# Segment sums of a Mamba-2 block split into a rounded and a remaining product, with new instruction lists

**Trace summary.** The page is one execution under the profiler, slowest core; times in us unless marked ns, Lnnn a source line. Parts: engine busy times, 40 slices in busy tenths (PEclk is TensorE's granted clock), DMA queues, the critical chain, the costliest instruction groups (busy, mean ns, idle before and its releaser), DMA issues.

```text
span 103.1 us, 1994 instructions; the slowest of 8 cores (102.1 to 103.1 us)
## 1 busy us (share of the span) xinstructions
PE 91.8 (89%) x570; PEld 78.3 (76%) x570; DVE 82.9 (80%) x276; ACT 58.5 (57%) x137; POOL 62.2 (60%) x102
## 2 busy tenths in 40 slices
PE   3467698999999999999969999899999989999990
PEld 1340694878886869966648998798899979999990
DVE  5799999956999997994581679589669989998961
ACT  5101643937666890066669725685937968846600
POOL 5047798640053599999769970832956628588600
DMA  2889897100000000000000000000000000000101
GB/s 60 135 275 269 277 287 285 34 0 0 0 0 0 10 3 0 0 3 0 0 0 6 0 0 0 0 6 0 0 0 0 6 3 0 0 0 0 54 3 51
DMA packets 3742, 4.56 MB, mean 44 GB/s; under 512 B 402, under 2 KB 3091, under 8 KB 3476
## 3 DMA queue, kind: packets, MB, share of 16 engines
q1 hardware_dynamic: 3588, 4.30, 15.1%
q10 hardware_dynamic: 144, 0.13, 0.4%
HBM read 4.17 MB, written 0.26 MB: 43 GB/s over the span
## 4 chain that ended last, share of the span: by engine, by line
PE 63%; DVE 18%; POOL 7%; issue 6%; ACT 4%; DVEq 0%; POOLq 0%
PE bank L234 57%; POOL rstd L1159 3%; DVE stats L811 2%; DVE bank L973 1%; POOL Ddiag L1189 1%; PE bank L331 1%; DVE cv L852 1%; DVE yt L979 1%; DVE cent L827 1%; DVE h L841 1%; PE bank L271 1%; POOL var_e L1156 1%; DVE H L786 1%; DVE mv L816 1%; PE bank L446 1%
## 5 line engine op out<-in xcount | busy, mean ns | idle before, releaser
L1284 POOL TENSOR_TENSOR late<-late,tbc 128x512 f32<-128x512 f32 x12 | 15.5, 1288 | 8.3 <-DVE tbc L1090 7.9
L234 PE MATMUL bank<-w_hi,wexp_hi 128*128 128x256 f32 x64 | 19.0, 297 | 0.0
L234 PE MATMUL bank<-w_lo,wexp_hi 128*128 128x256 f32 x64 | 18.0, 281 | 0.1
L234 PE MATMUL bank<-w_hi,wexp_lo 128*128 128x256 f32 x64 | 17.9, 279 | 0.0
L762 ACT ACTIVATE bank<-bank,b1e_half 128x256 f32<-128x256 f32 x30 | 11.9, 442 | 2.5 <-PE bank L234 2.3
L1075 DVE SCALAR_TENSOR_TENSOR late<-bank,vec,combB 128x256 f32<-128x256 f32 x30 | 12.8, 476 | 0.2 <-issue 0.2
L234 PEld LDWEIGHTS bank<-w_lo,wexp_hi 128*128 128x128 f32 x64 | 12.0, 188 | 0.3 <-DVE w_lo L1016 0.3
L234 PEld LDWEIGHTS bank<-w_hi,wexp_hi 128*128 128x128 f32 x64 | 12.1, 188 | 0.2
L234 PEld LDWEIGHTS bank<-w_hi,wexp_lo 128*128 128x128 f32 x64 | 12.1, 188 | 0.0
L1159 POOL TENSOR_TENSOR rstd<-var_e,minus_half 128x2 f32<-128x2 f32 x14 | 10.0, 714 | 1.2
L852 DVE SCALAR_TENSOR_TENSOR cv<-bank,convh,cv 128x256 f32<-128x256 f32 x24 | 10.4, 474 | 0.1
(11 more groups left out here) (210 smaller groups left out, 244.1 us busy)
## 6 DMA issues: line engine op xcount, KB each, us to landing
late<-in_moe_w1T SPq DMA_DIRECT2D x2, 1024.0 KB, 10.4
xin<-in_xin SPq DMA_DIRECT2D x4, 128.0 KB, 4.2
wp<-in_in_projT SPq DMA_DIRECT2D x1, 322.0 KB, 5.2
wmod<-in_wmod SPq DMA_DIRECT2D x1, 256.0 KB, 7.2
w1m<-in_mlp_w1T SPq DMA_DIRECT2D x1, 256.0 KB, 10.1
w2m<-in_mlp_w2T SPq DMA_DIRECT2D x1, 256.0 KB, 9.9
wmod<-in_wmod ACTq DMA_DIRECT2D x1, 128.0 KB, 2.5
wout<-in_out_projT SPq DMA_DIRECT2D x1, 128.0 KB, 9.7
```

What stands on the lines that cost most here:

```text
L234: mm = lambda o, l, r, start, stop: pe.matmul(o, l, r, start=start, stop=stop, skip_group_check=True)
L1284: tt(acc[:, m_, :, :], acc[:, m_, :, :], gg[:, n % RG, :, :], ALU.add).then_inc(S["acc_added"], 1)
```

**Starting point.**

| what | value |
|---|---|
| median of 3 executions | 105.17 us (104.93 to 105.53) |
| profiled execution, its own time | 104.8 us |
| span of its slowest core, the one profiled | 103.1 us (cores 102.1 to 103.1) |
| TensorE matmul, busy | 91.8 us, 89% |
| VectorE, busy | 82.9 us, 80% |
| ScalarE, busy | 58.5 us, 57% |
| GpSimd, busy | 62.2 us, 60% |
| granted TensorE clock | 1.0 on all cores |
| chain that ended last | PE 63%, DVE 18%, POOL 7%, issue 6%, ACT 4% |

**Task.**

```python
# per sequence: LayerNorm, modulation, Mamba-2, MLP, LayerNorm, mixture of 8 experts (top 2)
def step(h, inp):
    x_t, dt_t, B_t, C_t = inp
    dA = jnp.exp(dt_t * A)
    h = h * dA[:, :, None, None] + (dt_t[:, :, None] * x_t)[..., None] * B_t[:, None, None, :]
    y = jnp.einsum('bhpn,bn->bhp', h, C_t)
    return (h, y)
...
out = out + eo * comb[..., e:e + 1]      # experts, eo = (a * sigmoid(b)) @ Wo + bo
```

**Modification.**

`a` is split into `a_hi`, rounded to float32r by ScalarE (`ahi`), and the remainder `a_lo`, by GpSimd (`alo`). GpSimd builds the rounded operand `m1a` from `a_hi`; ScalarE builds the remaining operand `m1l`, four activations of 128x128 a chunk (`mlo`). TensorE does two float32r products with `after_r`, a float32r copy of the mask (`aft`), added in one bank. `m1a` and `m1l` hold two chunks and are used again for the second unit; `Wt`, which shared the memory of `m1a`, has its own buffer of two chunks. Some semaphores are merged. The lists of all four engines are new: three of five `warm` steps are gone, the first four `hi` steps stand earlier, and `gelus 1`, which stood before `v 2`, stands after it.

```diff
-        m1a = sb("m1a", [P, MU, CU, NH, P]); Wt = m1a
+        a_hi = sb("a_hi", [P, MU, CU, NH], F32R); a_lo = sb("a_lo", [P, MU, CU, NH])
+        m1a = sb("m1a", [P, CU, NH, P], F32R); m1l = sb("m1l", [P, CU, NH, P], F32R); Wt = sb("Wt", [P, CU, NH, P])
...
             def seg(n, bank):
                 pe.wait_ge(S["m1a_ready"], n + 1)
                 t = take(pe, bank, ("seg", n), ("W_ready", n + 1))
-                mm(t[:, :], after[:, :], m1a[:, n // CU, n % CU, :, :].rearrange("p h t -> p (h t)"), True, True).then_inc(S["seg_ps"], 1)
+                m_, c = divmod(n, CU)
+                pe.wait_ge(S["m1l_ready"], n + 1)
+                mm(t[:, :], after_r[:, :], m1a[:, c, :, :].rearrange("p h t -> p (h t)"), True, False)
+                mm(t[:, :], after_r[:, :], m1l[:, c, :, :].rearrange("p h t -> p (h t)"), False, True).then_inc(S["seg_ps"], 1)
...
+            def ahi(m_):                                            # ScalarE
+                act.wait_ge(S["a_ready"], group(PU + m_) + 1)
+                f(a_hi[:, m_, :, :], a[:, dchunks(PU + m_), :], ACT.Copy).then_inc(S["a_hi_ready"], 1)
+            def aft(u):
+                act.wait_ge(S["masks_ready"], 1)
+                f(after_r[:, :], after[:, :], ACT.Copy)
+            def mlo(n):
+                m_, c = divmod(n, CU)
+                act.wait_ge(S["masks_ready"], 1)
+                act.wait_ge(S["a_lo_ready"], m_ + 1)
+                if m_:
+                    act.wait_ge(S["seg_ps"], n - CU + 1)
+                for hh in range(NH):
+                    m = f(m1l[:, c, hh, :], upto[:, :], ACT.Copy, scale=a_lo[:, m_, c, hh:hh + 1])
+                m.then_inc(S["m1l_ready"], 1)
...
             def m1a_(n):                                            # GpSimd
                 u, c = PU + n // CU, n % CU
-                pool.wait_ge(S["a_ready"], group(u) + 1)
-                tt(m1a[:, u - PU, c, :, :], bcast(upto[:, :], 1, [P, NH, P]), bcast(a[:, FIRST.index(u) * CU + c, :], 2, [P, NH, P]), ALU.mult)\
+                pool.wait_ge(S["a_hi_ready"], u - PU + 1)
+                if n >= CU:
+                    pool.wait_ge(S["seg_ps"], n - CU + 1)
+                tt(m1a[:, c, :, :], bcast(upto[:, :], 1, [P, NH, P]), bcast(a_hi[:, u - PU, c, :].bitcast(F32), 2, [P, NH, P]), ALU.mult)\
                     .then_inc(S["m1a_ready"], 1)
+            def alo(m_):
+                pool.wait_ge(S["a_hi_ready"], m_ + 1)
+                tt(a_lo[:, m_, :, :], a[:, dchunks(PU + m_), :], a_hi[:, m_, :, :].bitcast(F32), ALU.subtract).then_inc(S["a_lo_ready"], 1)
...
             def wt(n):                                              # VectorE
+                if m_:
+                    dve.wait_ge(S["yi_ps"], m_)
...
 ORDER = {    # the new lists, cut to the stretch of the segment sums
     "tensor":
+        ... convx 3 0, z 2 3, seg 0 6, g 2 7, btm 1 2, xtm 0 4, convy 3 1, suf 0 2, st 0 7, xtm 1 2, z 3 6, seg 1 4, H0 0 2,
+        intra 2 5, inter 2 2, st 1 3, convp 3 1, yzT 2 4, op 2 2, cum 3 4, btm 3 3, seg 2 0, xtm 3 5, g 3 1, seg 3 6, n2T 2 4, st 2 5,
+        hid 0 1, hid 1 2, hid 2 0, hid 3 3, mlp 2 7, inter 3 3, intra 3 5, n4T 2 0, warm 0 4, warm 1 7, logit 2 6, ...
     "scalar":
+        ... mlo 0, xtanh 0, convp 1, ecs 2, decay 0, btm 1, xtanh 1, tap3 3, ahi 1, dec 0, mlo 1, z 2, decay 1, hi 4, hi 5,
+        hi 6, z 3, xtanh 3, mlo 2, squares 2, yzT 2, convp 3, btm 3, mlo 3, decay 2, ecs 3, hi 7, v 2, gelus 1,
+        gelu 0, gelu 1, gelu 2, gelu 3, exps 1, decay 3, w 2, ...
```

More of the change, by code:

```diff
@@ L41 @@
 wo_loaded wexp0_loaded wexp1_loaded masks_filled
-masks_ready silu_c_ready silu_row_ready moda_ps modb_ps moda_read modb_read gain_chain ga_ready conv_ps
-convh_ready taps_ready c_tanh half_ready zeros_ready A_exp A_ready wout_ready w2m_ready wo_ready rows_made Ddiag_ready
-b1h_ready pick_ready combT_zero wexp_hi_ready wexp_lo_ready xa_mv xa_rstd xa_cent h_ready h_mv
+masks_ready silu_c_ready silu_row_ready moda_ps modb_ps moda_read gain_chain ga_ready conv_ps
+convh_ready taps_ready c_tanh zeros_ready A_ready wout_ready w2m_ready wo_ready rows_made Ddiag_ready
+pick_ready combT_zero wexp_hi_ready wexp_lo_ready xa_mv xa_rstd xa_cent h_ready h_mv
 h_rstd h_shift n1_ready n1T_ps u_ready halo_ready dt_ps dt_read nab_ready dt_chain ew_ready a_ready behind_pair behind_ready xv_ps yv_ps
 tap3_ready conv_tap pc_ps pc_read x_tanh z_ps z_tanh xs_silu b_silu c_silu z_silu xtm_ps btm_ps btm_ready suf_ps
-dec_ready dw_ready xdep_ready H0_ps H_ready cum_ps ecs_ready g_ps gm_ready m1a_ready seg_ps L_ready W_ready xdt_ready
+dec_ready dw_ready xdep_ready H0_ps H_ready cum_ps ecs_ready g_ps gm_ready m1a_ready m1l_ready a_hi_ready a_lo_ready seg_ps L_ready W_ready xdt_ready
 xde_ready yi_ps st_ps Hd_ready int_ps yt_ready y_ready yz_ready ssq_ready y_rstd yzT_ps yzT_ready op_ps x2_ready
@@ L59 @@
     "tensor": """
[L60 to L69, removed]
@@ L70 @@
-        combB 5 1, combB 6 6, gates 10 7, gates 11 1, values 10 5, values 11 2, values 12 4, values 13 3, gates
-        12 5, values 14 7, bias 2 0, combB 7 6, gates 13 2, end 2 6, gates 14 6, gates 15 4, values 15 2, bias 3
-        0, end 3 7, direct 14 7, direct 15 4
+        moda 0 2, rowp 0 3, tapw 0 2, n1T 1 3, modb 0 1, n1T 2 4, dtp 1 7, dtp 2 5, convy 2 5, convx 2 0, n1T 0
+        6, convp 2 4, dtp 0 1, convy 0 3, n1T 3 6, convx 0 2, dtp 3 3, convx 1 5, convp 0 6, btm 2 1, convy 1 1,
@@ new lines @@
+        xtm 2 0, btm 0 4, convp 1 7, cum 2 6, convx 3 0, z 2 3, seg 0 6, g 2 7, btm 1 2, xtm 0 4, convy 3 1, suf
+        0 2, st 0 7, xtm 1 2, z 3 6, seg 1 4, H0 0 2, intra 2 5, inter 2 2, st 1 3, convp 3 1, yzT 2 4, op 2 2,
+        cum 3 4, btm 3 3, seg 2 0, xtm 3 5, g 3 1, seg 3 6, n2T 2 4, st 2 5, hid 0 1, hid 1 2, hid 2 0, hid 3 3,
+        mlp 2 7, inter 3 3, intra 3 5, n4T 2 0, warm 0 4, warm 1 7, logit 2 6, yzT 3 0, gates 0 7, op 3 3,
+        values 0 6, combT 2 4, gates 1 5, gates 2 3, combB 0 1, values 1 4, n2T 3 1, gates 3 0, values 2 6,
@@ new lines @@
+        combB 1 2, hid 4 1, hid 5 7, hid 6 4, hid 7 5, values 3 2, combB 2 6, mlp 3 7, gates 4 3, values 4 0,
+        combB 3 4, gates 5 2, values 5 7, n4T 3 6, values 6 0, logit 3 1, gates 6 3, gates 7 7, values 7 4,
+        gates 8 5, combT 3 6, values 8 1, bias 2 0, combB 4 2, gates 9 6, values 9 3, gates 10 2, combB 5 4,
+        combB 6 1, values 10 7, values 11 5, end 2 4, gates 11 3, combB 7 6, gates 12 1, values 12 7, values 13
+        0, gates 13 5, values 14 6, gates 14 7, values 15 1, bias 3 2, gates 15 6, direct 14 2, end 3 1, direct
@@ L73 @@
+        15 3
     """,
     "scalar": """
[L75 to L79, removed]
@@ L80 @@
-        gelu 5, gelu 6, gelu 7, tanh 3, combB 2, tanh 4, combB 3, w 3, tanh 5, ex 3, tanh 6, combT 3, tanh 7,
-        tanh 8, combB 4, combB 5, tanh 9, combB 6, exps 1, tanh 10, tanh 11, tanh 12, combB 7, tanh 13, tanh 14,
-        tanh 15
+        loads 0, setup 0, rows 0, n1 1, n1 2, u 1, halo 0, u 2, hi 0, hi 1, hi 2, n1 0, ew 0, exps 0, hi 3, aft
+        0, tap3 2, u 0, n1 3, convp 2, u 3, tap3 0, ew 1, ahi 0, xtanh 2, btm 2, convp 0, tap3 1, btm 0, mlo 0,
+        xtanh 0, convp 1, ecs 2, decay 0, btm 1, xtanh 1, tap3 3, ahi 1, dec 0, mlo 1, z 2, decay 1, hi 4, hi 5,
@@ new lines @@
+        hi 6, z 3, xtanh 3, mlo 2, squares 2, yzT 2, convp 3, btm 3, mlo 3, decay 2, ecs 3, hi 7, v 2, gelus 1,
+        gelu 0, gelu 1, gelu 2, gelu 3, exps 1, decay 3, w 2, squares 3, yzT 3, ex 2, tanh 0, combT 2, tanh 1,
+        combB 0, tanh 2, v 3, gelus 0, combB 1, gelu 4, gelu 5, gelu 6, gelu 7, tanh 3, combB 2, tanh 4, combB
+        3, w 3, tanh 5, ex 3, tanh 6, tanh 7, combT 3, combB 4, tanh 8, combB 5, tanh 9, tanh 10, combB 6, tanh
+        11, tanh 12, combB 7, tanh 13, tanh 14, tanh 15
@@ L83 @@
     """,
     "vector": """
[L85 to L94, removed]
@@ L95 @@
-        14, last 15, end 3
+        setup 0, silu 0, statx 1, moda 0, cent 1, statx 2, h 1, cent 2, statx 0, h 2, cent 0, statx 3, h 0, taps
+        0, cent 3, gains 0, dte 0, h 3, dt 0, dt 1, dt 2, dt 3, dt 4, dt 5, dt 6, tap 6, tap 7, dt 7, tap 8, B
+        2, dt 8, chosen 0, dt 9, dte 1, dt 10, dt 11, dt 13, dt 12, tap 0, dt 14, tap 1, dt 15, x 2, C 2, dt 16,
+        B 0, dt 17, tap 2, tap 3, xdt 2, tap 4, dt 18, dt 19, dt 20, x 0, B 1, dt 21, tap 5, dt 22, dt 23, dt
+        24, dt 25, gm 2, x 1, wt 0, xdep 0, xdep 1, tap 9, z 2, tap 10, wt 1, H0 0, tap 11, H 1, yt 2, y 2, yz
@@ new lines @@
+        2, x 3, z 3, H 2, B 3, x2 2, C 3, xdt 3, n2 2, gm 3, wt 2, H 3, x4 2, wt 3, yt 3, n4 2, y 3, yz 3, wlo
+        2, lg 2, top 2, comb 2, x2 3, combT 2, n2 3, weigh 0, weigh 1, product 0, product 1, weigh 2, product 2,
+        weigh 3, product 3, x4 3, weigh 4, n4 3, product 4, weigh 5, wlo 3, lg 3, top 3, comb 3, weigh 6,
+        product 5, combT 3, product 6, weigh 7, weigh 8, product 7, product 8, weigh 9, weigh 10, product 9, end
```

(44 more changed lines are left out.)

**Estimate beforehand.** The prediction took TensorE to set the pace from about 18 us on, with VectorE nearly as full from 28 to 36 us. It summed 105.17 - 1.5 (cheaper products) + 0.6 (ScalarE) = 104.3 us, range 102.8 to 105.9 us.

**Effect.** Change in run time: +0.99%.

The changed kernel takes 106.27 us (106.02 to 106.52, 4 runs), the kernel before beside it 105.16 us: ratio 1.0099, with a 95% interval of 1.0064 to 1.0135. It is slower by about 1.1 us. Beside the two runs with later remainders five of the seven executions of the kernel before were in a slower state of the chip (median of all 108.62 us, the two others 105.47 and 106.05 us), so no ratio is given for those two runs.

A forecast was written before the change was run, and what follows sets the result against it.

The forecast's parts named there:

- About 1.1 us of chunks 0 and 1 lies on the path, since TensorE is full there, and 0.4 us of chunks 2 and 3: Segment products: 1.1 us of chunks 0 and 1 counts, half or less of chunks 2 and 3; 1.5 us gross gain.
- The size of the saving: Segment products: float32 1.02 to 1.10 us against a 0.48 us float32r pair, freeing 0.55 to 0.6 us a chunk.
- ScalarE as the price, 0.6 us: MLP of unit 2: activations (6.8 us in all) and table load behind `v 2` start its second product 0.6 us later.
- The way to the other side: Operands late at every `seg`, table load exposed: 3.4 + 1.3 against 2.2 us freed, half absorbed; 106.2 us; slower 0.22.

**Why the prediction was wrong.**

The forecast was 104.3 us (102.8 to 105.9), faster; the kernel takes 106.27 us, slower by 1.1 us. The main cause is the order in the new instruction lists, to which the forecast gave no term. With two cheap float32r products a chunk, no remaining operand, and the same buffers and semaphores, the kernel took 105.14 us with the old lists and 106.44 us with the new ones: 1.3 us for the lists. And the gain from the cheaper products was not there in the old lists, from whose trace it was reckoned.

- **"About 1.1 us of chunks 0 and 1 lies on the path, since TensorE is full there, and 0.4 us of chunks 2 and 3": this step failed.** With the two cheaper products in the old lists, and one copy of the mask as the only added work, the kernel took 105.14 us beside 105.07 us, ratio 1.0016 (0.9991 to 1.0041). In the kernel before TensorE was busy for 8.00 us from 28 to 36 us, but VectorE was busy for 7.90. The state product behind the segment products starts 0.1 us after VectorE has written its operand `xdep`. That waits 0.22 us for GpSimd's weights `dw`, which in turn follow from VectorE's `a` (`dt` times `A`). First segment product to state product took 5.70 us with the float32 product and 5.71 us with the cheaper pair. The forecast had named VectorE as nearly as full and still counted the gain. In the new lists the whole split did save 1.2 us (107.47 us with one float32 product, 106.27 us with the split), but only of what these lists had cost.
- **The size of the saving** was also too large. A pair was reckoned at 0.48 us, and took 0.55; the float32 product, reckoned at 1.02 to 1.10 us, held TensorE for 0.86 to 0.98 us until the next product started (35.76 to 36.62 and 31.44 to 32.42 us on core 0). The saving is 0.3 to 0.4 us a chunk instead of 0.55 to 0.6.
- **The new lists were given no term: this is the larger miss.** On core 0 they finish `xdep`, the operand of the state products of the half before, 1.26 us later: the second group of `a` comes at 34.18 instead of 33.56 us, and from `a` to `xdep` it takes 2.83 instead of 2.19 us, since GpSimd begins its steps behind `a` 0.33 us later and has a step of 1.04 us ahead of `dw` (the operand of chunk 1) where the old list had one of 0.73 us. Later steps win most of that back, 0.37 us is left, and the expert stage then loses 0.74 us, 17.57 instead of 16.83 us from the last router weights to the last sum. In that stage the last expert waits 0.65 us for GpSimd's sums. With the old order put back from the first router product on, the kernel took 105.54 us, ratio 1.0052 instead of 1.0099, about half of the loss. With one float32 product in the new lists it took 107.47 us: the lists then cost 2.4 us, of which the split gives 1.2 back.
- **ScalarE as the price, 0.6 us:** this term failed too. A group of four activations took 1.26 us instead of 1.7. Without the sixteen activations, and with the same number of products, the kernel took 106.44 us, so they cost nothing in the new lists. The table load, now behind the input of the MLP (`v 2`), did not hold TensorE: from the first MLP product to the second kind it took 1.97 us (53.10 to 55.07 on core 0) against 2.34 us before.
- **The way to the other side** that the forecast named, remaining operands late at every segment product and the table load exposed, was given 106.2 us, close to the measured time, by a mechanism that did not occur: on core 0 the remaining operand of chunk 0 was ready at 30.2 us and its pair of products started at 31.96 us. That the number was close is luck. It also does not follow from its own terms: half of 3.4 + 1.3 - 2.2 us on top of 105.17 us gives 106.4 us.
- That ScalarE's groups are harmless holds for their places in the new lists. In the old lists, with the places chosen here, the whole split took 106.98 us: TensorE waited 1.06 us behind the first group and `dec` stood behind the second. The new lists thus hold the split's work without a stall of its own, at the price of a later `xdep`. Whether some order has both is open; so is which single step of the lists up to the router costs the remaining half. Moving GpSimd's operand of chunk 1 forward did not win it, alone (106.64 us) or with `pick_r`, the step that held VectorE then, moved out of its way (107.66 us). The second of these brought `xdep` forward by 0.6 us but made TensorE wait 1.3 instead of 0.3 us later on, so it does not say what an earlier `xdep` alone is worth.

**What to carry to other kernels.**

Where two engines are full in the same stretch, ask which of them ends last at the next product that needs both; work taken off the other one becomes a wait. New lists are a change of their own and need a term: follow one late operand through them (here `a`, `dec`, `dw`, `xdep`) and count what each engine does in between. Before a step of GpSimd is moved into its idle time, look at what VectorE runs there. Where a moved step makes TensorE wait longer, look at the granted clock behind that wait too.

**What the runs showed of the hardware.**

VectorE can be held by a running GpSimd operation. An operation of VectorE on 128x16 with both inputs in SBUF, `pl<-pl,s`, takes 0.17 us in the median and took 1.02 us in the changed kernel beside `wexp_lo` (GpSimd's remainder of expert weights), and 1.12 us beside `pick_r` in the run with the operand of chunk 1 made earlier; it ended within 0.04 us of the GpSimd operation each time (22.24 against 22.21 us on core 0 of the changed kernel). The lines of that operation, changed kernel, core 0, and then the run with the operand of chunk 1 made earlier, core 5 (least, median and greatest ns, first and last start in us):

```profile
L937 DVE SCALAR_TENSOR_TENSOR pl<-pl,s x10: 165/174/1020, 19.2 to 33.6; 128x16 f32<-128x16 f32 x10
```
```profile
L934 DVE SCALAR_TENSOR_TENSOR pl<-pl,s x10: 166/176/1115, 19.1 to 34.5; 128x16 f32<-128x16 f32 x10
```

With `pick_r` moved away, the three operations took 0.58 instead of 1.53 us. VectorE operations that read one input from PSUM kept their 0.87 us for two under the same `pick_r` (the `cv` pair at 30.45 us).

The Trainium skill, "SBUF — State Buffer", section "Who interferes with whom", has this rule: a VectorE instruction with two SBUF inputs contends with a GpSimd instruction that reads SBUF. The section "SBUF: two separate sides" of the same page of the Trainium skill adds that whichever starts first gets the shared pair of ports for the whole instruction. The traces agree: one operation of 0.17 us took 1.12 us.

The same page of the Trainium skill says in "Who interferes with whom" that a VectorE instruction with at most one SBUF input, outside the two-port modes, does not contend; the `cv` pair beside `pick_r`, at 0.87 us, agrees. A single SBUF input alone did not protect an operation: `pl<-s`, a TENSOR_SCALAR of 128x16 from SBUF to SBUF, took 1.48 instead of 0.17 us beside `pick_r` in the run with GpSimd's remainders moved later.

Such a hold costs only what is on the path: removing the 1.02 us one at 21 us brought the first `a` forward by 0.12 us (24.37 to 24.25 us on the fastest core), while the one at 31 us came through to the second `a` in full, 0.93 us (35.11 against 34.18 us).

TensorE's granted clock fell to its lower level (1.2 instead of 2.4 GHz) during or shortly behind waits that the moved steps had made. With GpSimd's remainders of expert weights later, TensorE stood some 2.5 us for VectorE's `Cc`, and the clock fell on all eight cores; a float32r product of 128x512 then took 0.77 instead of 0.48 us. With the operand of chunk 1 earlier and `pick_r` later, TensorE stood 1.3 us on every core, and the clock fell on three of them and stayed at 1.00 on the other five. In the changed kernel, with 0.3 us in this place, it did not fall. What decides between the cores is not shown here.
